# v's bias by an identity product, v copied by ScalarE, one mask by VectorE, moved fillers and maximum turns in a banded attention block

## The chip, the cores and the metric

The kernel runs on the 8 cores of one Trainium2 chip, each with its own two of the sixteen batch entries and no exchange between cores. The metric is the time on the device of the slowest core, in microseconds (us). TensorE does the matrix products (its weight loads are listed apart), VectorE and ScalarE the element-wise work and all reading of PSUM, GpSimd element-wise work in SBUF, SyncE most of the DMA issues. PSUM has eight banks of 512 f32 columns; the kernel holds them as `s_ps[0..3]` and `t_ps[0..3]`.

## The reference

x and ctx are 16 x 64 x 256 f32. Per batch entry:

- x is normalised over its last axis (256) and taken as 256 tokens of 64 channels; q, k, v = tokens times `w_in` plus `b_in`, with 8 heads of width 8.
- scores = q k / sqrt(8), only where |query - key| <= 64; softmax; times v; times `w_out` plus `b_out`.
- the result is transposed, relu, times ctx, mixed over channels by `w_ct` plus `b_ct`, and added to x.
- a second block normalises again and adds a feed-forward part: 8 experts of width 128, the best 2 by softmax of a gate, and one shared expert.

The change touches only the attention.

## The kernel before, in words

A core's two batch entries fill the 128 partitions (2 x 64 channels). 16 pairs of entry and head are done in four rounds (`ROUNDS`) of four heads (`G`); a round's four heads sit in four row groups of 32 partitions, in banks `s_ps[g]` and `t_ps[g]`. FIRST is heads 0 and 1 of a round, SECOND is heads 2 and 3. Each head has two blocks of 128 x 192 (128 queries and the 192 keys that the band can reach).

For each round r:

1. TensorE makes the scores with queries on partitions in `s_ps[g]` (`score`, L491-495), four heads beside one another in the array.
2. VectorE adds the band mask and takes each query's maximum, one instruction per head and half (`maxima`, L301-308, recorded at L304; 32 in all). Then it splits the maxima into two bf16 parts: `max_head` (L292-294) and `max_rest` (L296-299). Before, these two stand after the first and the second maximum of the next round.
3. TensorE makes the scores again, with keys on partitions, in `t_ps[g]` (`score_t`, L497-500; in the last round FIRST goes to `s_ps[0]` and `s_ps[1]`, `t_bank` L144).
4. `turn_max` (L539-547): eight products with an identity turn the maxima into rows, in columns 384 to 511 of `t_ps[0]` and `t_ps[1]` (`s_ps[3]` in the last round). ScalarE copies them into `mrow` (L197-199; VectorE in the last round, L346).
5. `less_max` (L549-559): small products subtract the maxima from the scores in PSUM. ScalarE takes the exponential of two banks at once (`exp`, L201-206).
6. GpSimd sets what lies outside the band to zero with four selects for each round and pair (L250-263). In the last round TensorE adds the mask instead (`band_t`, L522, with `bandb`).
7. `outputs(j)` (L561-576): sixteen products of exponentials and v, the row sum among them, into `pv_bank[j]`. VectorE transposes, takes reciprocals and divides (`turn_outputs`, `reciprocal`, `divide`, L310-321), and turns back.

Every engine has its own instruction list, written out by hand in the order in which it runs, with semaphores between engines. TensorE's list from L578 on: scores of round 0; v's product (L583-585); five filler products that only keep the engine busy (`keep_warm`, L586); then for r = 0 to 2 a **block 1** (scores of round r+1, FIRST, with `score_t` of round r-1, SECOND) and a **block 2** (scores of round r+1, SECOND, with `score_t` of round r, FIRST), followed by `turn_max(r)` and, for r < 2, `less_max(r, FIRST)`; then a **block 3** (`score_t` of round 2, SECOND, and round 3, FIRST) and the tail: `less_max` of round 2 for both pairs, `outputs(0)`, `band_t`, `turn_max(3)`, `outputs(1)`, and so on to `outputs(3)` and the output product.

v: TensorE's product into `t_ps[0]` (L584), then VectorE adds the bias and writes `v` (L336-339) between the maxima of head 0 and head 1 of round 0. Block 2 of r = 0 waits for that, as `t_ps[0]` is used again (L512).

DMAs, all issued by SyncE in this order: x, `early` (w_q, w_k, w_v and small things), `masks` (band and v's bias), `late` (identity, w_o, ...), ctx, and the feed-forward weights.

Of the kernel before, what the change touches and what calls it, by code (L numbers as in the profile page):

```python
# [12 lines left out]
P = 128  # L13
# [5 lines left out]
BAND = 64  # L19
# [3 lines left out]
WARM_Y = 1  # L23
RAW = 2
WARM_X, WARM_STAT, WARM_ROOT, WARM_MAX = 7, 2, 1, 5
# [4 lines left out]
PE_BAND = ROUNDS - 1  # L30
HALVED = NE - 2
# [12 lines left out]
EARLY, EARLY_N = layout((("w_q", P), ("w_k", P), ("w_v", P), ("b_q", 1), ("b_k", 1), ("of_round", ROUNDS),  # L44
                         ("b_q_round", ROUNDS)))
MASKS, MASKS_N = layout((("band", 2 * W), ("b_v", P)))
# [3 lines left out]
def build(nc, x, ctx_in, pack_early, pack_masks, pack_late, w_ffn, out):  # L50
    with ExitStack() as st:
# [3 lines left out]
        def ps(name):  # L55
# [11 lines left out]
        pv_bank = [s_ps[2], t_ps[0], t_ps[1], s_ps[3]]  # L67
# [8 lines left out]
        w_q, w_k, w_v, b_q, b_k, of_round, b_q_round = (early[:, s] for s in EARLY.values())  # L76
        band = masks[:, MASKS["band"]].rearrange("p (t w) -> p t w", t=2)
        b_v = masks[:, MASKS["b_v"]]
# [3 lines left out]
        bandb = sb("bandb", [P, 2, W], BF16)  # L82
        minus = sb("minus", [P, P], BF16)
# [38 lines left out]
            k_done q_done k_ready q0_ready q_ready v_done v_ready bandb_ready  # L122
            s_done max_done head_ready mparts_ready mt_done mrow_ready last_mrow_ready t_done exp_done band_done
# [20 lines left out]
        def t_bank(r, g):  # L144
            return s_ps[g] if r == ROUNDS - 1 and g in FIRST else t_ps[g]
# [30 lines left out]
        def _(act):  # L176
# [14 lines left out]
            act.copy(identb[:, :], ident).then_inc(S["identb_ready"], 1)  # L191
            act.wait_ge(S["x_in"], 16)
# [8 lines left out]
            def exp(r, pair):  # L201
                act.wait_ge(S["t_done"], exped(r, pair))
                ps_all = s_all if r == ROUNDS - 1 and pair == FIRST else t_all
                act.activation(pt[:, r, pair[0]:pair[1] + 1, :, :].rearrange("p g t w -> p g (t w)"),  # L204
                               ps_all[:, pair[0]:pair[1] + 1, 0:2 * W],
# [32 lines left out]
        def _(pool):  # L238
# [10 lines left out]

            for r in range(ROUNDS):  # L250
                if r == PE_BAND:
                    continue
                for pair in (FIRST, SECOND):
                    pool.wait_ge(S["exp_done"], exped(r, pair))
# [13 lines left out]
        def _(dve):  # L268
# [32 lines left out]
            def maxima(r, g):  # L301
                dve.wait_ge(S["s_done"], scored(r, g))
                for qt in range(2):
                    ins = dve.tensor_tensor_reduce(masked[:, r, g, qt, :], s_ps[g][:, W * qt:W * qt + W],  # L304
                                                   band[:, qt, :], 1.0, NEG, ALU.add, ALU.max, mx[:, r, qt, g:g + 1])
                    if g == 0 and r > 0:
                        (max_head, max_rest)[qt](r - 1)
# [158 lines left out]
        def _(pe):  # L466
# [30 lines left out]
            def score_t(r, g, kt):  # L497
                pe.matmul(t_bank(r, g)[:, W * kt:W * kt + W], k32[rows(g), P * kt:P * kt + P],  # L498
                          qm[rows(g), r, BAND * kt:BAND * kt + W], start=kt == 0, stop=False,
                          skip_group_check=True)  # L500
# [38 lines left out]
            def turn_max(r):  # L539
# [7 lines left out]
                ins.then_inc(S["mt_done"], 1)  # L547
# [228 lines left out]
```

## Time and profile before

| | us |
|---|---|
| median of 3 runs | 47.23 |
| lowest, highest | 47.06, 47.35 |
| the profiled execution | 47.34 |
| its span on the slowest core (core 6), first to last instruction | 45.5 |
| spans of the other cores | 44.3 to 45.3 |
| TensorE, VectorE, ScalarE, GpSimd busy on core 6 | 39.5, 29.8, 15.9, 11.1 |

The profiled execution's time has 1.8 us around the span. Times of instructions count from the start of the span on core 6. Engines in rows: PE is TensorE's products, PEld its weight loads, DVE VectorE, ACT ScalarE, POOL GpSimd. Ends of products are modelled; starts are recorded. An f32 product is listed as two instructions. The idle time in brackets is that of the engine before the row, with what ended it.

### The profile page before, as it was taken

How to read it: one execution, taken by the hardware profiler on the slowest of the kernel's cores; microseconds unless marked ns; L12 is line 12 of the kernel's file. 1: busy time of each engine (PE TensorE's matmuls, PEld its weight loads, DVE VectorE, ACT ScalarE, POOL GpSimd, SP SyncE). 2: the span in 40 equal slices, each digit the busy share in tenths (PEclk: the TensorE clock that was granted, in tenths of full speed). 3: DMA queues.
4: the chain of work that ended last, by engine and by line, in shares of the span. 5: the costliest groups of instructions: out<-in, count | busy, mean ns of one | idle time of the engine just before them, and what ended most of it. 6: DMA issues, size and time to landing. Idle time of an engine off the chain costs nothing.

```text
span 45.5 us, 1145 instructions; the slowest of 8 cores (44.3 to 45.5 us)
## 1 busy us (share of the span) xinstructions
PE 39.5 (87%) x415; PEld 28.4 (62%) x416; DVE 29.8 (65%) x153; ACT 15.9 (35%) x37; POOL 11.1 (24%) x33
## 2 busy tenths in 40 slices
PE   2999987999859968899998997899999999999500
PEld 1421194855537566574644796799999999898300
DVE  2006315199995997984943967706968989978920
ACT  3900008980037669439255000245143222102000
POOL 4900480000001995965960000050000000000000
PEclk9999999999999999999999999999999999999999
DMA  0396699899999895000000000000000000000012
GB/s 0 76 187 114 191 332 310 259 299 300 316 324 340 316 372 208 8 0 0 14 0 0 0 0 0 0 0 0 14 0 0 0 0 0 0 0 0 0 47 68
DMA packets 1444, 4.66 MB, mean 102 GB/s; under 512 B 160, under 2 KB 928, under 8 KB 1056
## 3 DMA queue, kind: packets, MB, share of 16 engines
q1 hardware_dynamic: 1296, 4.54, 33.6%
q10 hardware_dynamic: 144, 0.07, 0.5%
q8 instruction: 3, 0.05, 0.4%
q14 instruction: 1, 0.01, 0.0%
HBM read 4.47 MB, written 0.13 MB: 101 GB/s over the span
## 4 chain that ended last, share of the span: by engine, by line
PE 65%; DVE 9%; ACT 6%; DMA 6%; issue 5%; POOL 1%; DVEq 1%; ACTq 0%; POOLq 0%
PE s_ps L492 11%; PE s_ps L661 11%; PE t_ps L661 7%; DMA xin<-x 6%; PE t_ps L498 4%; PE t_ps L687 4%; PE s_ps L574 4%; PE t_ps L556 3%; PE t_ps L483 2%; DVE masked L304 2%; PE t_ps L469 2%; PE s_ps L687 2%; DVE acc L407 2%; ACT pt L204 2%; ACT mrow L199 2%
## 5 line engine op out<-in xcount | busy, mean ns | idle before, releaser
L304 DVE CUSTOM_DVE_ANT_0 masked<-s_ps,masks 128x192 f32<-128x192 f32 x32 | 9.7, 350 | 2.3 <-PE s_ps L492 2.3
L492 PE MATMUL s_ps<-k,qm 32*128 32x192 f32 x64 | 6.5, 342 | 0.6 <-ACT k L185 0.2
L469 PE MATMUL t_ps<-const-bfloat16-1.0 128*128 128x512 bf16 (+1 forms) x16 | 6.1, 537 | 0.9 <-PEq L770 0.8
L498 PE MATMUL t_ps<-qm,k 32*128 32x192 f32 x56 | 6.4, 346 | 0.1
L258 POOL TENSOR_SCALAR_AFFINE_SELECT pt<-pt 128x128 f32<-128x128 f32 (+1 forms) x12 | 4.2, 354 | 9.3 <-ACT pt L204 9.3
L204 ACT ACTIVATE pt<-t_ps 128x768 f32<-128x768 f32 x7 | 5.6, 811 | 2.4 <-PE t_ps L556 2.4
L492 PEld LDWEIGHTS s_ps<-k,qm 32*128 32x128 f32 x64 | 4.7, 184 | 2.2 <-issue 1.5
L661 PE MATMUL s_ps<-xn2T,wffn 128*128 128x128 f32 x32 | 4.8, 279 | 0.0
L661 PEld LDWEIGHTS s_ps<-xn2T,wffn 128*128 128x128 f32 x32 | 4.5, 191 | 0.5 <-issue 0.2
L469 PEld LDWEIGHTS t_ps<-const-bfloat16-1.0 128*128 128x128 bf16 x17 | 1.9, 120 | 4.4 <-issue 2.2
L498 PEld LDWEIGHTS t_ps<-qm,k 32*128 32x128 f32 x56 | 4.4, 184 | 0.3 <-issue 0.3
L260 POOL TENSOR_SCALAR_AFFINE_SELECT pt<-pt 128x256 f32<-128x256 f32 (+1 forms) x12 | 4.2, 350 | 0.0
L230 ACT ACTIVATE th<-s_ps 128x128 f32<-128x128 f32 x7 | 1.9, 276 | 5.3 <-PE s_ps L661 5.3
L661 PE MATMUL t_ps<-xn2T,wffn 128*128 128x128 f32 x24 | 3.7, 275 | 0.0
L241 POOL TENSOR_TENSOR rs<-ve,mhalf 128x1 f32<-128x1 f32 x2 | 1.1, 564 | 8.6 <-DVE ve L280 8.6
L661 PEld LDWEIGHTS t_ps<-xn2T,wffn 128*128 128x128 f32 x24 | 3.2, 192 | 0.0
L556 PE MATMUL t_ps<-mrow,minus 2*128 2x192 bf16 x28 | 2.1, 243 | 1.0 <-ACT mrow L199 1.0
L304 DVE DVE_READ_ACCUMULATOR2_ANT mx<- 128x1 f32 x32 | 2.6, 80 | 0.0
L687 PE MATMUL t_ps<-wffn,g 128*128 128x256 f32 x8 | 2.5, 390 | 0.0
L199 ACT CAST mrow<-t_ps 128x256 bf16<-128x256 f32 x3 | 1.1, 372 | 3.7 <-PE t_ps L545 3.7
L687 PE MATMUL s_ps<-wffn,g 128*128 128x256 f32 x8 | 2.2, 380 | 0.0
L374 DVE SCALAR_TENSOR_TENSOR u<-th,s_ps 128x128 f32<-128x128 f32 x7 | 2.0, 281 | 0.3 <-ACT th L230 0.3
(115 smaller groups left out, 67.7 us busy)
## 6 DMA issues: line engine op xcount, KB each, us to landing
wffn<-w_ffn SPq DMA_DIRECT2D x3, 1152.0 KB, 12.0
masks<-pack_masks SPq DMA_DIRECT2D x1, 256.0 KB, 4.8
late<-pack_late SPq DMA_DIRECT2D x1, 205.0 KB, 5.4
early<-pack_early SPq DMA_DIRECT2D x1, 197.0 KB, 3.5
xin<-x SPq DMA_DIRECT2D x1, 128.0 KB, 2.9
ctx<-ctx_in SPq DMA_DIRECT2D x1, 128.0 KB, 5.3
out<-acc ACTq DMA_DIRECT2D x1, 64.0 KB, 1.6
out<-acc SPq DMA_DIRECT2D x1, 64.0 KB, 1.6
```

What stands on the lines that cost most here:

```text
L199: act.copy(mrow[:, r, :].rearrange("p (t q) -> p t q", t=2), turned(r)).then_inc(S["mrow_ready"], 1)
L204: act.activation(pt[:, r, pair[0]:pair[1] + 1, :, :].rearrange("p g t w -> p g (t w)"), ps_all[:, pair[0]:pair[1] + 1, 0:2 * W], ACT.Exp, ...
L258: pool.affine_select(out=low, in_=low, compare_op=ALU.is_ge, fill=0.0, base=BAND - BAND * kt, pattern=[[0, 2], [1, edge]], channel_multipl ...
L260: ins = pool.affine_select(out=high, in_=high, compare_op=ALU.is_ge, fill=0.0, base=BAND + BAND * kt - edge, pattern=[[0, 2], [-1, W - edge]],
L304: ins = dve.tensor_tensor_reduce(masked[:, r, g, qt, :], s_ps[g][:, W * qt:W * qt + W], band[:, qt, :], 1.0, NEG, ALU.add, ALU.max, mx[:, ...
L374: dve.scalar_tensor_tensor(out=u[:, i, :], in0=th[:, i, :], scalar=1.0, in1=hs[:, i, :] if i < RAW else hidden_slot(i)[0], op0=ALU.add, op ...
L469: pe.matmul(bank[:, 0:width], ones, ones_row[:, 0:width], start=True, stop=True)
L492: ins = pe.matmul(s_ps[g][:, W * qt:W * qt + W], qm[rows(g), r, P * qt:P * qt + P], k32[rows(g), BAND * qt:BAND * qt + W], start=True, sto ...
L498: pe.matmul(t_bank(r, g)[:, W * kt:W * kt + W], k32[rows(g), P * kt:P * kt + P], qm[rows(g), r, BAND * kt:BAND * kt + W], start=kt == 0, s ...
L556: ins = pe.matmul(t_bank(r, g)[:, W * kt:W * kt + W], minus[32 * g:32 * g + 2, :], mrow[32 * g:32 * g + 2, r, BAND * kt:BAND * kt + W], st ...
L661: return pe.matmul((h1, h3)[n], wffn[:, e, (2 * n + c) * P:(2 * n + c + 1) * P], xt[:, c, :], start=(c == 0), stop=(c == 1))
L687: pe.matmul(down_slot(i), g_[:, i, :], wffn[:, ORDER[i], 4 * P:], start=True, stop=True).then_inc(S["down_done"], 1)
```

## The change

- v's weights move from the first packed input (`early`) to the second (`masks`).
- v's bias is added by TensorE: after v's products, one f32 product of the identity with the bias, 256 columns, into the same bank. TensorE waits for `masks` ahead of v's products and for `late` ahead of this one. ScalarE then copies v from PSUM (after the copy to `identb`), and VectorE's addition goes.
- Fillers: five after v become one; one is added after round 1's FIRST scores and two (in `t_ps[3]`) after block 2 of r = 0.
- Block 2: the maximum turns stand between its two halves. The copy to `mrow` waits for the end of the block. `less_max(r, FIRST)` comes right after for all of r = 0 to 2; for r = 2 `outputs(0)` stands ahead of it, and block 3 waits for the maxima of head 2 of round 3.
- VectorE: `max_head(r)` right after the round's last maximum, `max_rest(r)` after the first maximum of the next round.
- `outputs(0)` goes to `s_ps[0]`; the last round's FIRST scores go to `s_ps[1]` and `s_ps[2]`. The output product waits until VectorE has read `s_ps[0]`.
- The mask of round 2, SECOND is VectorE's: one minimum of two heads' exponentials (128 x 768) with a tile `inside` that GpSimd makes early (3e38 in the band, 0 outside). It stands after the division of output 0, ahead of the transpose of output 1. GpSimd's four selects for it go.

```diff
+WARM_SCORES, WARM_ROWS = 1, 2
-WARM_X, WARM_STAT, WARM_ROOT, WARM_MAX = 7, 2, 1, 5
+WARM_X, WARM_STAT, WARM_ROOT, WARM_MAX = 7, 2, 1, 1
+DVE_BAND = (ROUNDS - 2, SECOND)
...
-EARLY, EARLY_N = layout((("w_q", P), ("w_k", P), ("w_v", P), ("b_q", 1), ("b_k", 1), ("of_round", ROUNDS),
+EARLY, EARLY_N = layout((("w_q", P), ("w_k", P), ("b_q", 1), ("b_k", 1), ("of_round", ROUNDS),
-MASKS, MASKS_N = layout((("band", 2 * W), ("b_v", P)))
+MASKS, MASKS_N = layout((("w_v", P), ("band", 2 * W), ("b_v", P)))
...
-        pv_bank = [s_ps[2], t_ps[0], t_ps[1], s_ps[3]]
+        pv_bank = [s_ps[0], t_ps[0], t_ps[1], s_ps[3]]
...
+        inside = sb("inside", [P, 2, W])
...
-            return s_ps[g] if r == ROUNDS - 1 and g in FIRST else t_ps[g]
+            return s_ps[1 + g] if r == ROUNDS - 1 and g in FIRST else t_ps[g]
...
+            act.wait_ge(S["fill_ready"], 2)
+            act.wait_ge(S["v_done"], 1)
+            act.copy(v[:, :, :, :, 0:D].rearrange("p a b h d -> p a (b h) d"),
+                     v_ps[:, 0:2 * P].rearrange("p (a n d) -> p a n d", a=2, d=D)).then_inc(S["v_ready"], 1)
...
-                ps_all = s_all if r == ROUNDS - 1 and pair == FIRST else t_all
+                ps_all = s_all[:, 1:3] if r == ROUNDS - 1 and pair == FIRST else t_all[:, pair[0]:pair[1] + 1]
-                               ps_all[:, pair[0]:pair[1] + 1, 0:2 * W],
+                               ps_all[:, :, 0:2 * W],
...
+            pool.wait_ge(S["masks_in"], 16)
+            pool.tensor_scalar(inside[:, :, :], band, -NEG, None, ALU.add).then_inc(S["inside_ready"], 1)
+
+                    if (r, pair) == DVE_BAND:
+                        continue
...
-                    if g == 0 and r > 0:
-                        (max_head, max_rest)[qt](r - 1)
+                    if g == 0 and qt == 0 and r > 0:
+                        max_rest(r - 1)
...
-                    if r == 0 and g == 0:
-                        dve.wait_ge(S["v_done"], 1)
-                        dve.tensor_tensor(v[:, :, :, :, 0:D].rearrange("p a b h d -> p a (b h) d"),
-                                          v_ps[:, 0:2 * P].rearrange("p (a n d) -> p a n d", a=2, d=D),
-                                          b_v.rearrange("p (n d) -> p n d", d=D).unsqueeze(1).to_broadcast([P, 2, NB * H, D]),
-                                          ALU.add).then_inc(S["v_ready"], 1)
-            max_head(ROUNDS - 1)
+                max_head(r)
-            for j in range(ROUNDS):
+
+            def band_last():
+                dve.wait_ge(S["inside_ready"], 1)
+                dve.wait_ge(S["exp_done"], exped(*DVE_BAND))
+                r, (lo, hi) = DVE_BAND
+                part = pt[:, r, lo:hi + 1, :, :].rearrange("p g t w -> p g (t w)")
+                dve.tensor_tensor(part, part, inside[:, :, :].rearrange("p t w -> p (t w)").unsqueeze(1).to_broadcast([P, 2, 2 * W]),
+                                  ALU.min).then_inc(S["last_band_done"], 1)
+
+            turn_outputs(0)
+            dve.wait_ge(S["mt_done"], ROUNDS)
+            dve.tensor_copy(mrow[:, ROUNDS - 1, :].rearrange("p (t q) -> p t q", t=2),
+                            turned(ROUNDS - 1)).then_inc(S["last_mrow_ready"], 1)
+            reciprocal(0)
+            divide(0)
+            band_last()
+            for j in range(1, ROUNDS):
-                if j == 0:
-                    dve.wait_ge(S["mt_done"], ROUNDS)
-                    dve.tensor_copy(mrow[:, ROUNDS - 1, :].rearrange("p (t q) -> p t q", t=2),
-                                    turned(ROUNDS - 1)).then_inc(S["last_mrow_ready"], 1)
...
-                ins.then_inc(S["mt_done"], 1)
+                if r == ROUNDS - 1:
+                    ins.then_inc(S["mt_done"], 1)
...
-                    pe.wait_ge(S["max_done"], maxed(last, 2))
+                    pe.wait_ge(S["max_done"], maxed(last, 0))
-                    pe.wait_ge(S["band_done"], 2 * (j + 1))
+                    pe.wait_ge(S["band_done"], min(2 * (j + 1), 2 * DVE_BAND[0] + 1))
+                    if j == DVE_BAND[0]:
+                        pe.wait_ge(S["last_band_done"], 1)
...
                 for qt in range(2):
                     for g in pair:
                         score(0, g, qt)
+            pe.wait_ge(S["masks_in"], 16)
             for kt in range(2):
-                ins = pe.matmul(v_ps[:, P * kt:P * kt + P], xn[:, P * kt:P * kt + P], w_v, start=True, stop=True)
-            ins.then_inc(S["v_done"], 1)
+                pe.matmul(v_ps[:, P * kt:P * kt + P], xn[:, P * kt:P * kt + P], w_v, start=kt == 0, stop=False,
+                          skip_group_check=True)
+            pe.wait_ge(S["late_in"], 16)
+            pe.matmul(v_ps[:, 0:2 * P].rearrange("p (a n) -> p a n", a=2), ident, b_v.unsqueeze(1).to_broadcast([P, 2, P]),
+                      start=False, stop=True, skip_group_check=True).then_inc(S["v_done"], 1)
             keep_warm(WARM_MAX, t_ps[1])
             pe.wait_ge(S["minus_ready"], 1)
             for r in range(last):
                 wait_scores(r + 1, FIRST)
                 if r == 0:
                     scores(1, FIRST)
+                    keep_warm(WARM_SCORES, t_ps[1])
                 else:
                     wait_scores_t(r - 1, SECOND)
                     both(r + 1, FIRST, r - 1, SECOND)
                     less_max(r - 1, SECOND)
                 wait_scores(r + 1, SECOND)
                 wait_scores_t(r, FIRST)
-                both(r + 1, SECOND, r, FIRST)
-                turn_max(r)
-                if r + 1 < last:
-                    less_max(r, FIRST)
+
+                for n in range(2):
+                    for g in SECOND:
+                        score(r + 1, g, n)
+                    for g in FIRST:
+                        ins = score_t(r, g, n)
+                    if n == 0:
+                        turn_max(r)
+                ins.then_inc(S["mt_done"], 1)
+                if r == 0:
+                    keep_warm(WARM_ROWS, t_ps[3])
+                if r + 1 == last:
+                    outputs(0)
+                less_max(r, FIRST)
             wait_scores_t(last - 1, SECOND)
-            pe.wait_ge(S["max_done"], maxed(last, FIRST[1]))
+            pe.wait_ge(S["max_done"], maxed(last, 2))
             for kt in range(2):
                 for g in SECOND:
                     score_t(last - 1, g, kt)
                 for g in FIRST:
                     score_t(last, g, kt)
-            less_max(last - 1, FIRST)
             less_max(last - 1, SECOND)
-            outputs(0)
             pe.wait_ge(S["bandb_ready"], 1)
             band_t(FIRST)
             turn_max(last)
...
+            pe.wait_ge(S["o1_ready"], 1)
```

## Rows read from the trace of the kernel before

**Rows 1.** Cores view: span of a core and mean granted TensorE clock
```profile
core 4: 45.3 us, clock 1.000
core 6: 45.5 us, clock 1.000
```

**Rows 2.** Waits of core 4: total us, times, longest
```profile
PEld t_ps L483 <- DMA early<-pack_early: 0.6, 1, 0.6
```

**Rows 3.** Chain that ended last, share of the span by engine
```profile
PE 65%; DVE 9%; ACT 6%; DMA 6%; issue 5%; POOL 1%; DVEq 1%; ACTq 0%; POOLq 0%
```

**Rows 4.** Windows, core 6: us, busy PE, PEld, DVE, ACT, POOL, granted clock, DMA
```profile
11.72:14.69 2.97, 2.48 (x48) 1.74 (x49) 2.51 (x19) 1.18 (x2) 0.07 (x1) 1.00 1.02 335
17.66:20.78 3.12, 2.98 (x64) 2.06 (x65) 2.65 (x20) 1.78 (x3) 2.40 (x8) 1.00 0.07 20
```

**Rows 5.** Timeline, start of the maxima: start us, us, engine, line, operation, count
```profile
9.33 1.25 PE L469 MATMUL t_ps<-const-bfloat16-1.0 128*128 128x512 bf16 x5
...
9.53 0.42 DVE L336 TENSOR_TENSOR v<-t_ps,masks 128x256 f32<-128x256 f32 x1
...
10.15 0.35 DVE L304 CUSTOM_DVE_ANT_0 masked<-s_ps,masks 128x192 f32<-128x192 f32 x1
...
10.65 1.50 PE L492 MATMUL s_ps<-k,qm 32*128 32x192 f32 x10
...
11.26 0.35 DVE L304 CUSTOM_DVE_ANT_0 masked<-s_ps,masks 128x192 f32<-128x192 f32 x1
```

**Rows 6.** Timeline of TensorE, block 2 of r = 0 and its turns
```profile
11.72 0.43 PE L492 MATMUL s_ps<-k,qm 32*128 32x192 f32 x2
...
12.00 0.33 PE L498 MATMUL t_ps<-qm,k 32*128 32x192 f32 x2
...
12.33 0.33 PE L498 MATMUL t_ps<-qm,k 32*128 32x192 f32 x2
12.58 0.29 PE L545 MATMUL t_ps<-identb,mparts 128*32 128x128 bf16 x8
```

**Rows 7.** Timeline, from the turns of r = 0 to the next block 2
```profile
12.93 0.37 ACT L199 CAST mrow<-t_ps 128x256 bf16<-128x256 f32 x1 [2.81 <-PE t_ps L545]
...
13.36 0.34 PE L556 MATMUL t_ps<-mrow,minus 2*128 2x192 bf16 x4 [0.48 <-ACT mrow L199]
...
14.69 0.43 PE L492 MATMUL s_ps<-k,qm 32*128 32x192 f32 x2
```

**Rows 8.** Timeline of TensorE, block 3 and the tail
```profile
18.96 0.43 PE L498 MATMUL t_ps<-qm,k 32*128 32x192 f32 x2
...
19.69 0.38 PE L556 MATMUL t_ps<-mrow,minus 2*128 2x192 bf16 x8
19.99 0.86 PE L574 MATMUL s_ps<-pt,v 128*32 128x192 f32 x16
20.78 0.50 PE L524 MATMUL s_ps<-bandb,identb 128*128 128x384 bf16 x2
```

**Rows 9.** Timeline, what stands around output 2
```profile
19.57 0.34 DVE L304 CUSTOM_DVE_ANT_0 masked<-s_ps,masks 128x192 f32<-128x192 f32 x1
...
19.96 0.18 DVE L294 CAST mparts<-mx 128x8 bf16<-128x8 f32 x1
...
22.13 0.23 DVE L320 TENSOR_TENSOR o<-o,rden 128x64 f32<-128x64 f32 x1
22.27 0.44 DVE L312 STREAM_TRANSPOSE o<-t_ps 128x256 f32<-128x256 f32 x1
...
22.99 0.32 DVE L320 TENSOR_TENSOR o<-o,rden 128x64 f32<-128x64 f32 x1
...
23.65 0.48 PEld L574 LDWEIGHTS t_ps<-pt,v 128*32 128x32 f32 x16 [0.16 <-POOL pt L260]
...
23.76 0.81 ACT L204 ACTIVATE pt<-t_ps 128x768 f32<-128x768 f32 x1 [0.48 <-PE t_ps L556]
...
24.57 0.45 DVE L312 STREAM_TRANSPOSE o<-t_ps 128x256 f32<-128x256 f32 x1 [1.27 <-PE t_ps L574]
```

More of the change, by code:

```diff
@@ L75, in build @@
         ctx = sb("ctx", [P, T])
-        w_q, w_k, w_v, b_q, b_k, of_round, b_q_round = (early[:, s] for s in EARLY.values())
+        w_q, w_k, b_q, b_k, of_round, b_q_round = (early[:, s] for s in EARLY.values())
         band = masks[:, MASKS["band"]].rearrange("p (t w) -> p t w", t=2)
-        b_v = masks[:, MASKS["b_v"]]
+        w_v, b_v = masks[:, MASKS["w_v"]], masks[:, MASKS["b_v"]]
         ident, w_o, w_ct, b_o, b_ct, iota = (late[:, LATE[n]] for n in ("ident", "w_o", "w_ct", "b_o", "b_ct", "iota"))
@@ L121, in build @@
             fill_ready minus_ready identb_ready tiny_ready stat1_done mv1_done ve1_done mhalf_ready rs1_done xn_ready
-            k_done q_done k_ready q0_ready q_ready v_done v_ready bandb_ready
-            s_done max_done head_ready mparts_ready mt_done mrow_ready last_mrow_ready t_done exp_done band_done
+            k_done q_done k_ready q0_ready q_ready v_done v_ready bandb_ready inside_ready
+            s_done max_done head_ready mparts_ready mt_done mrow_ready last_mrow_ready t_done exp_done band_done last_band_done
             pv_done o1_ready rden_ready o2_ready oT_ready o_done xb_ready xmid_ready y_ready x2_done
@@ L497, in score_t @@
             def score_t(r, g, kt):
-                pe.matmul(t_bank(r, g)[:, W * kt:W * kt + W], k32[rows(g), P * kt:P * kt + P],
-                          qm[rows(g), r, BAND * kt:BAND * kt + W], start=kt == 0, stop=False,
-                          skip_group_check=True)
+                return pe.matmul(t_bank(r, g)[:, W * kt:W * kt + W], k32[rows(g), P * kt:P * kt + P],
+                                 qm[rows(g), r, BAND * kt:BAND * kt + W], start=kt == 0, stop=False,
+                                 skip_group_check=True)
             def wait_scores(r, pair):
@@ L582, in _ @@
                         score(0, g, qt)
+            pe.wait_ge(S["masks_in"], 16)
             for kt in range(2):
-                ins = pe.matmul(v_ps[:, P * kt:P * kt + P], xn[:, P * kt:P * kt + P], w_v, start=True, stop=True)
-            ins.then_inc(S["v_done"], 1)
+                pe.matmul(v_ps[:, P * kt:P * kt + P], xn[:, P * kt:P * kt + P], w_v, start=kt == 0, stop=False,
+                          skip_group_check=True)
+            pe.wait_ge(S["late_in"], 16)
+            pe.matmul(v_ps[:, 0:2 * P].rearrange("p (a n) -> p a n", a=2), ident, b_v.unsqueeze(1).to_broadcast([P, 2, P]),
+                      start=False, stop=True, skip_group_check=True).then_inc(S["v_done"], 1)
             keep_warm(WARM_MAX, t_ps[1])
@@ L737 @@
     w_qk, b_qk, rows_of = w_qk.reshape(2, P, P), b_qk.reshape(2, P, 1), rows_of.reshape(P, ROUNDS)
-    early = {"w_q": w_qk[0], "w_k": w_qk[1], "w_v": twice(w_in[2 * C:].T), "b_q": b_qk[0], "b_k": b_qk[1], "of_round": rows_of,
+    early = {"w_q": w_qk[0], "w_k": w_qk[1], "b_q": b_qk[0], "b_k": b_qk[1], "of_round": rows_of,
              "b_q_round": np.where(rows_of > 0, b_qk[0], 0.0)}
@@ L748 @@
     band = np.stack([np.where(np.abs(P * t + row - BAND * t - col) <= BAND, 0.0, NEG) for t in range(2)], axis=1)
-    masks = {"band": band.reshape(P, 2 * W), "b_v": np.broadcast_to(np.tile(b_in[2 * C:], NB), (P, P))}
+    masks = {"w_v": twice(w_in[2 * C:].T), "band": band.reshape(P, 2 * W), "b_v": np.broadcast_to(np.tile(b_in[2 * C:], NB), (P, P))}
     late = {"ident": np.eye(P), "w_o": w_o.reshape(P, P), "b_o": np.tile(b_out, 2).reshape(P, 1), "w_ct": twice(w_ct), "b_ct": np.tile(b_ct, 2).reshape(P, 1),
```

## The prediction, made before the changed kernel was run

> **What bounds the kernel now.** I read the cores first, since the slowest sets the time. Core 6 has a span of 45.5 us, core 4 45.3, both at a clock of 1.000 [rows 1]; the profiled execution took 47.34, 1.8 more than the span, against a median of 47.23. Sums below are shifts of the profiled execution and are put on the median. A measurement of this kernel can tell about 1%, 0.47 us, from no change.
>
> The chain that ended last shows TensorE with 65% [rows 3]. It doesn't show whether TensorE works or waits for a round trip, so I cut the attention into stretches from one block 2 to the next [rows 4]. A round lasts 2.97 us; TensorE is busy for 2.48 of it, VectorE for 2.51. Neither is full. The timeline shows what closes the round: block 2 starts at 11.72, the turns at 12.58, ScalarE's copy of the rows at 12.93, `less_max` of FIRST at 13.36, and the next block 2 at 14.69, 1.33 later; in these 1.33 lie block 1 on TensorE and FIRST's exponential on ScalarE [rows 6, 7]. So a round is 1.64 us from block 2's start over turns and copy to `less_max`, and 1.33 back. VectorE sets only the first start: until then TensorE waits for maxima. From block 3 on TensorE runs nearly without a gap: 2.98 busy of 3.12 [rows 4]. What follows the last exponential at 23.76 is not touched, so the result is the shift of that instruction.
>
> **The first part: v off VectorE.** v's addition stands at 9.53 for 0.42 between maxima. Maxima follow one another every 0.28; across the addition the fourth starts at 10.15 where it would start at about 9.74. So the fourth and the eighth maximum move by 0.41: to 9.74 and 10.85 [rows 5]. Round 1's FIRST scores started at 10.65, 0.50 after the fourth maximum's start; they move to 10.24. TensorE must be free by then: v's products are issued by 9.33, where the fillers begin. The bias product isn't in the trace. It has 256 columns in f32, so two instructions; an f32 instruction of 192 columns takes 0.16 [rows 6], so one of 256 takes 0.21 and the product 0.43. Its bounds are 0.21 (one instruction) and 0.86 (twice the estimate). I take 0.43, and one filler of 0.22 after it (five lie in 1.25, the last 0.38 long): 9.98. Up to 0.69 it is hidden under the maxima; at 0.86 it costs 0.17 here.
>
> ScalarE's copy of v is 128x256 from PSUM like the copy of the rows, 0.37 [rows 7], or up to VectorE's 0.42; it ends near 10.5, while block 2 needs it at 11.3. The copies behind it on ScalarE move by as much, and its next urgent work is the row copy at 12.9, so up to 1 us there is free.
>
> Block 2 of r = 0 waits for the eighth maximum: 11.72 less 11.26 is 0.46, so the gate opens at 10.85 + 0.46 = 11.31. But the new filler ahead of it is in the way. A pair of heads' four scores are four steps as in a block, whose last products start 0.61 after the first [rows 6]; the filler starts after a change from the 32-row tiles to the whole array. That change is in the rows: block 2's last products start at 12.33, the turns at 12.58, 0.25 later, where a step inside takes 0.16 (from 12.00, third step, to 12.33, last). So a change costs 0.09 over the streaming. The filler starts at 10.24 + 0.60 + 0.25 = 11.09, streams 0.22, changes back 0.09: block 2 starts at 11.40, not 11.31. **Gain at its start: 0.32** (bounds: 0.41 if the change back is free, 0.15 if the bias product is at its upper bound).
>
> The two fillers in `t_ps[3]` after this block take 0.44 and lie in the wait for the row copy, which lasts 0.48 of TensorE's time [rows 7]; cost 0 (0.1 if they end late).
>
> **The second part: turns inside block 2.** They don't shorten the path: the row copy now waits for the block's end instead of the turns' end. Before, from block 2's start: last products at 0.61, turns at 0.86, end at 12.58 + 0.29 - 11.72 = 1.15. After: the last products of the first half start at 0.28 (12.00), the turns at 0.28 + 0.25 = 0.53, their last one 0.07 later (0.29 less the 0.22 of one), then 0.05 of streaming and 0.09 for the change back: 0.74. The second half starts like the first, 0.24 to its second step and 0.05 to its last products: 1.03, and ends 0.33 later: 1.36 [rows 6]. **Cost 0.21 per round.** The trace has no turn between two halves; the bounds are -0.14 (both changes and the slow first step gone: last products at 0.68, end 1.01) and 0.30 (the change back as dear as the 0.25 to the turns, less 0.05 + 0.09, on top). I take 0.21, since the change to the turns is a row and only the way back is assumed alike.
>
> The Trainium skill, "TensorEngine Tiling (Array Packing)", section Key Properties, says: "Mode switching requires drain". The 0.25 against 0.16 above is such a drain on the way in; the way out isn't shown in any row. By the rule both ways cost and the sum is the forecast's; were there none, it would be that of the second rival below.
>
> Are the turns' inputs there? `max_head` right behind the last maximum starts 0.39 after it (19.57 to 19.96 [rows 9]) instead of under the next one. For r = 0: 10.85 + 0.39 = 11.24, next maximum 11.32, `max_rest` 11.60 to 11.79, and 0.1 for the semaphore: 11.89, against turns at 11.40 + 0.53 = 11.93. Just in time; in later rounds the first maximum starts ahead of block 2, so there is room. SECOND's scores come at 1.36 instead of 0.94 after the start, so VectorE waits about 0.25 per round there; its last maximum then lets the next block 2 go at 1.40 + 3 x 0.28 + 0.46 = 2.70, before the 3.18 of a round: hidden.
>
> So block 2 of r = 1 starts at -0.32 + 0.21, of r = 2 at **-0.32 + 0.42 = +0.10**.
>
> **The third part: the tail, from block 2 of r = 2.** Before, `band_t` started 20.78 - 17.66 = 3.12 later, with `outputs(0)` behind block 3 and about 0.1 of waiting ahead of block 3 [rows 4, 8]. After: last products of block 2 at 1.03; `outputs(0)` at 1.28; it takes 20.78 - 19.99 = 0.79 with the change behind it: 2.07; four `less_max` products 0.17: 2.24; block 3 to its `less_max`, 19.69 - 18.96 = 0.73: 2.97; these four, 0.27: 3.24. **Cost 0.12**: the turns' 0.21 and a second group of `less_max`, less the wait that goes. The new wait of block 3, for head 2 of round 3, opens at 1.40 + 0.28 + 0.5 = 2.18, before 2.24; at most 0.1 if late. The row copy at 1.40 to 1.77 is hidden under `outputs(0)`. Everything from `band_t` to the last `less_max` keeps its length. **Sum: +0.10 + 0.12 = +0.22.**
>
> **VectorE's minimum.** GpSimd let go of output 2 at the latest possible moment: TensorE's weight load idled 0.16 for it [rows 9]. Now VectorE does it after the division of output 0, which ended at 22.36, so from 22.58. Its time: 128x192 took 0.35 and 128x256 0.42, so 0.07 for 64 columns; 768 columns give 0.42 + 0.56 = 0.98 (bounds 0.81, ScalarE's time for the same shape, and 1.62, twice that). It ends at 23.56, and output 2 can start at 23.65 + 0.22 = 23.87. Transpose and division of output 1 follow, 22.27 to 23.31 before, 1.04 long, so to 24.60; output 2's transpose is due at 24.57 + 0.22 = 24.79. Cost 0. GpSimd's `inside` runs while it is otherwise idle. The wait for output 0's transpose ahead of the output product was met 3 us earlier: 0.
>
> **The split of the DMAs.** The first packed input shrinks by a third. Core 4 waited up to 0.6 for it [rows 2], core 6 did not; there x comes late. So at most core 4 gains, and it isn't the slowest: 0.
>
> Forecast: 47.34 + 0.22 = 47.56 by the profiled execution, **47.45** on the median.
>
> **The rivals.**
>
> 1. *Changing tiles inside the block costs nothing extra* but the turns still take their streaming: 0.21 less in each of three blocks. Sum +0.22 - 0.63 = -0.41: 46.82, 0.9% faster. For it: only the way into the turns is a row. Against: that row shows 0.09 over the streaming, and the slow first step (0.24) after every start.
> 2. *The turns vanish inside the block*: -0.14 for each instead of +0.21, 3 x 0.35 less: +0.22 - 1.05 = -0.83: 46.40. This would be what the edit could give at best. Against: the same row, and that the array is full with four tiles at work.
> 3. *VectorE becomes the bound in the tail* (slower). If the minimum takes 1.62, it ends at 24.20, output 2 starts at 24.30 instead of 23.87, and output 1's division ends at 25.24 instead of before 24.79: output 2's transpose is 0.45 late, and output 3's, 0.95 behind it, about 0.43. Total +0.65: 47.88. It decides from a minimum longer than 1.17. For it: two f32 inputs over 768 columns beside GpSimd's selects; against: the slope of the two rows.
> 4. *TensorE loses the first gain*: the bias product or the filler late, +0.2 more than forecast: 47.65.
>
> **How the numbers follow.** Forecast 0.60, its own range 47.2 to 47.65 (the gain between 0.15 and 0.41, the cost per block 0.15 to 0.25, and 0.1 between measurements). Rival 1: 0.14. Rival 2: 0.10. Rival 3: 0.08. Rival 4: 0.05, and 0.03 for the rest of slower. The range leaves out rival 2 and half of rival 3's upper side: 46.75 to 47.8. Faster by over 1% (below 46.76) is rival 2 and a part of rival 1: 0.13. Slower by over 1% (above 47.70): rival 3 and a part of 4: 0.11. Within 1%: 0.76.
>
> **What would show it.** In the changed profile the addition of v is gone from VectorE and block 2 of r = 0 starts 0.3 earlier, with a filler right before it. Between the halves of block 2 there is a gap on both sides of the turns; from the block's start to the row copy it is 1.40 instead of 1.21. Rounds last about 3.18 instead of 2.97. The minimum takes about 1.0 and ends before output 2 is due. The forecast is wrong if rounds stay at 2.97 or get shorter, if the minimum takes over 1.2, or if the gain at the start is lost.

## The result and the profile after

The changed kernel takes 47.81 us (median of 4, 47.48 to 47.87), the one before 47.14 (46.74 to 47.35): ratio 1.0128, 95% interval 1.0078 to 1.0178. A second measurement, with medians of 47.64 and 47.28, gave 1.0094 (1.0057 to 1.0130). The change makes the kernel about 1% slower. The forecast was 47.45, +0.22, with 47.8 as the upper end: the direction came out, but the medians lie 0.67 apart, three times the forecast shift, and 47.81 stands at the very edge of the range. Executions in which a core's clock was held down for long are left out of all comparisons, so some kernels below have few runs.

The cores view comes first again (span and granted clock of each core):

```profile
core 0: 45.9 us, clock 0.997
core 1: 44.8 us, clock 1.000
core 2: 45.6 us, clock 1.000
core 3: 45.1 us, clock 1.000
core 4: 45.7 us, clock 1.000
```

Cores start at different times, as x arrives at different times, so I take VectorE's first maximum as zero (8.11 on core 0, 7.81 on core 1). From there to the last instruction it was 36.61 to 36.65 us on all eight cores before. After, five cores take 36.95 to 36.97, but core 0 takes 37.80, core 4 37.79 and core 2 37.51. There are two effects: 0.35 on every core, and a further 0.54 to 0.83 on three.

**The 0.35.** The timeline of core 0, around the first block 2 (start, length, engine, line, operation; L510 scores, L516 `score_t`, L563 turns, L487 fillers, L575 `less_max`); it answers to [rows 5 to 7]:

```profile
8.11 0.36 DVE L316 CUSTOM_DVE_ANT_0 masked<-s_ps,masks 128x192 f32<-128x192 f32 x1 [1.39 <-PE s_ps L510]
...
8.54 0.60 PE L609 MATMUL t_ps<-masks,late 128*128 128x256 f32 x2
8.97 0.38 PE L487 MATMUL t_ps<-const-bfloat16-1.0 128*128 128x512 bf16 x1
...
10.63 0.43 PE L510 MATMUL s_ps<-k,qm 32*128 32x192 f32 x2 [0.25 <-issue]
...
10.91 0.33 PE L516 MATMUL t_ps<-qm,k 32*128 32x192 f32 x2
11.17 0.29 PE L563 MATMUL t_ps<-identb,mparts 128*32 128x128 bf16 x8
11.39 0.43 PE L510 MATMUL s_ps<-k,qm 32*128 32x192 f32 x2
...
11.67 0.33 PE L516 MATMUL t_ps<-qm,k 32*128 32x192 f32 x2
11.93 0.61 PE L487 MATMUL t_ps<-const-bfloat16-1.0 128*128 128x512 bf16 x2
12.55 0.34 PE L575 MATMUL t_ps<-mrow,minus 2*128 2x192 bf16 x4
...
13.88 0.43 PE L510 MATMUL s_ps<-k,qm 32*128 32x192 f32 x2
```

Block 2 starts 2.52 behind the first maximum instead of 11.72 - 8.90 = 2.82: the gain of v is there, 0.30. The bias product starts at 8.54 and the filler behind it at 8.97, 0.43 later. Inside the block the turns start at 0.54 and the second half at 0.76. From the last start of one kind of tile to the first of the other it is 0.25 on the way in and 0.15 on the way back, 0.09 more than a step without a change in both cases: the way back costs what the way in does. The next block 2 comes 3.25 later, not 2.97. The row copy, on ScalarE:

```profile
12.12 0.37 ACT L206 CAST mrow<-t_ps 128x256 bf16<-128x256 f32 x1 [1.71 <-PE t_ps L516]
...
15.37 0.37 ACT L206 CAST mrow<-t_ps 128x256 bf16<-128x256 f32 x1 [0.65 <-PE t_ps L516]
```

It starts 1.49 behind the start of the block, where it was 1.21: 0.21 later as the products that it waits for end at 1.37 instead of 1.15 (worked out: 1.36), and another 0.07, as it starts 0.12 behind that end (11.67 + 0.33 = 12.00) and not 0.05. The ends of products are modelled, so the split of the 0.28 is less sure than the 0.28 itself. Two rounds cost 0.56, more than the 0.30 gained, and 0.08 comes in the tail.

**The stalls.** TensorE on core 0, from the last products of block 3 to the band product:

```profile
19.91 0.33 PE L516 MATMUL s_ps<-qm,k 32*128 32x192 f32 x2
20.04 0.33 PE L575 MATMUL t_ps<-mrow,minus 2*128 2x192 bf16 x3
20.97 0.24 PE L575 MATMUL t_ps<-mrow,minus 2*128 2x192 bf16 x1 [0.61 <-issue]
21.14 0.34 PE L542 MATMUL s_ps<-bandb,identb 128*128 128x384 bf16 x1
```

and on core 1:

```profile
19.73 0.36 PE L575 MATMUL t_ps<-mrow,minus 2*128 2x192 bf16 x4
20.03 0.34 PE L542 MATMUL s_ps<-bandb,identb 128*128 128x384 bf16 x1
```

Between the third and the fourth of four equal products TensorE waits, for nothing that the profile knows ("issue"). No semaphore stands there. The DMA view has a queue of kind "instruction". Core 0, window 18.6 to 19.0, then 19.61 to 21, in which the stall lies and no queue moves anything (columns: packets, MB, share of the DMA engines):

```profile
q8 instruction: 1, 0.02, 15.1%
q1 hardware_dynamic: 2, 0.01, 5.6%
...
DMA packets 0, 0.00 MB, mean 0 GB/s; under 512 B 0, under 2 KB 0, under 8 KB 0
```

On core 7, which doesn't stall, the packet comes earlier, while the weights (queue 1) still move, window 17.4 to 17.5:

```profile
q1 hardware_dynamic: 6, 0.05, 109.0%
q8 instruction: 1, 0.02, 57.0%
```

On core 0 one packet of 16 KB on queue 8 runs from 18.62 to 19.59. TensorE goes on at 20.97, 1.38 behind its end. Cores 2 and 4 give 1.37 and 1.44. The five others have the packet early enough. With the same 1.38, the eight cores before had it 10.8 to 11.7 behind the first maximum and came to it at 11.9. The profile doesn't say whose instructions queue 8 brings. That they are TensorE's follows from the place: on every stalled core, here and in the experiments, TensorE stops ahead of its 443rd or 444th recorded instruction, whether that is a `less_max` product or, in two kernels with two fewer instructions ahead of it, the band product.

The metric feels only a part of the stalls. In this execution core 0 has the longest span, 45.9 us, but core 7, without a stall and with a late first maximum (8.76), has 45.7.

VectorE's minimum and the copy of v are where they should be:

```profile
9.23 0.37 ACT L197 COPY v<-t_ps 128x256 f32<-128x256 f32 x1 [0.71 <-PE t_ps L609]
...
22.63 0.95 DVE L354 TENSOR_TENSOR pt<-pt,inside 128x768 f32<-128x768 f32 x1
```

### The profile page after: what moved, and what is told of

The parts are those of the page before. It is cut to its first block, busy times and chain, and to the rows that moved or that the text cites. A ratio compares the mean times of both kernels' runs of the same rounds, so it can differ in the third digit from the quotient of the medians.

```text
span 45.9 us, 1147 instructions; the slowest of 8 cores (44.8 to 45.9 us)
## 1 busy us (share of the span) xinstructions
PE 39.5 (86%) x415; PEld 28.2 (61%) x417; DVE 30.6 (67%) x153; ACT 16.4 (36%) x38; POOL 11.0 (24%) x30
## 4 chain that ended last, share of the span: by engine, by line
PE 69%; issue 6%; DVE 6%; ACT 5%; DMA 5%; POOL 1%; DVEq 1%; ACTq 0%; POOLq 0%
PE s_ps L510 14%; PE s_ps L696 11%; PE t_ps L696 7%; DMA xin<-x 5%; PE t_ps L575 4%; PE t_ps L722 4%; PE t_ps L516 4%; PE s_ps L595 4%; PE s_ps L722 2%; DVE acc L425 2%; ACT pt L211 2%; PE t_ps L487 2%; PE t_ps L678 2%; PE t_ps L501 2%; PE t_ps L563 1%
## 5 line engine op out<-in xcount | busy, mean ns | idle before, releaser
L510 PE MATMUL s_ps<-k,qm 32*128 32x192 f32 x64 | 7.3, 352 | 0.7 <-issue 0.3
L516 PE MATMUL t_ps<-qm,k 32*128 32x192 f32 x56 | 7.2, 358 | 0.0
L487 PE MATMUL t_ps<-const-bfloat16-1.0 128*128 128x512 bf16 (+1 forms) x14 | 5.3, 535 | 0.8 <-PEq L805 0.8
L510 PEld LDWEIGHTS s_ps<-k,qm 32*128 32x128 f32 x64 | 4.5, 183 | 2.4 <-issue 1.3
L270 POOL TENSOR_SCALAR_AFFINE_SELECT pt<-pt 128x128 f32<-128x128 f32 (+1 forms) x10 | 3.5, 349 | 8.1 <-ACT pt L211 8.1
L516 PEld LDWEIGHTS t_ps<-qm,k 32*128 32x128 f32 x56 | 4.3, 183 | 0.0
L487 PEld LDWEIGHTS t_ps<-const-bfloat16-1.0 128*128 128x128 bf16 x16 | 1.8, 123 | 4.0 <-issue 2.9
L575 PE MATMUL t_ps<-mrow,minus 2*128 2x192 bf16 x28 | 2.6, 244 | 1.2 <-issue 0.6
L272 POOL TENSOR_SCALAR_AFFINE_SELECT pt<-pt 128x256 f32<-128x256 f32 (+1 forms) x10 | 3.5, 348 | 0.0
L575 PEld LDWEIGHTS t_ps<-mrow,minus 2*128 2x128 bf16 x28 | 1.1, 93 | 2.1 <-ACT mrow L206 1.6
```

The source lines that it names most:

```text
L270: pool.affine_select(out=low, in_=low, compare_op=ALU.is_ge, fill=0.0, base=BAND - BAND * kt, pattern=[[0, 2], [1, edge]], channel_multipl ...
L272: ins = pool.affine_select(out=high, in_=high, compare_op=ALU.is_ge, fill=0.0, base=BAND + BAND * kt - edge, pattern=[[0, 2], [-1, W - edge]],
L487: pe.matmul(bank[:, 0:width], ones, ones_row[:, 0:width], start=True, stop=True)
L510: ins = pe.matmul(s_ps[g][:, W * qt:W * qt + W], qm[rows(g), r, P * qt:P * qt + P], k32[rows(g), BAND * qt:BAND * qt + W], start=True, sto ...
L516: return pe.matmul(t_bank(r, g)[:, W * kt:W * kt + W], k32[rows(g), P * kt:P * kt + P], qm[rows(g), r, BAND * kt:BAND * kt + W], start=kt ...
L575: ins = pe.matmul(t_bank(r, g)[:, W * kt:W * kt + W], minus[32 * g:32 * g + 2, :], mrow[32 * g:32 * g + 2, r, BAND * kt:BAND * kt + W], st ...
```

## The experiments

In what follows, and in the expectations, **A** is the path through the turns and the row copy, and **B** the explanation of the stalls: a block of TensorE's instructions, the packet on queue 8, comes late because it stands behind the feed-forward weights. "To the end" is always from the first maximum.

**Turns behind block 2 again.**

```diff
-                for n in range(2):
-                    for g in SECOND:
-                        score(r + 1, g, n)
-                    for g in FIRST:
-                        ins = score_t(r, g, n)
-                    if n == 0:
-                        turn_max(r)
-                ins.then_inc(S["mt_done"], 1)
+                both(r + 1, SECOND, r, FIRST)
+                turn_max(r)
```

> The changed kernel, with the maximum turns behind block 2 again (released by the turns' last product); all else stays. Theory A (path): from block 2's start to the row copy it goes from 1.48 to about 1.21 us, and a round from 3.25 to 2.97, as before the change. TensorE would reach the band product of the last round's first scores 11.6 us after the first maximum instead of 12.2. Theory B (code fetch): TensorE can't pass about its 443rd instruction until the block of instructions on queue 8 has come, 1.4 us after that packet's end, which lies 11.0 to 12.9 us behind the first maximum in the changed kernel. Then on most cores a new stall stands there, of 0.3 to 1.2 us, and the time is within 0.2 us of the changed kernel's though each round is 0.28 shorter. If only A holds, the time is about 0.5 us below the changed kernel's and below before's too (ratio to before about 0.99).

Measured: 46.89 us (three runs, 46.75 to 46.97), beside 47.60 for the changed kernel with only its packing of inputs undone (below) on the same chip; two runs of the kernel before gave 46.93 and 47.21 there. Block 2 follows block 2 in 2.97. The row copies of core 0 (first maximum 7.66):

```profile
11.39 0.37 ACT L206 CAST mrow<-t_ps 128x256 bf16<-128x256 f32 x1 [1.43 <-PE t_ps L563]
...
14.36 0.37 ACT L206 CAST mrow<-t_ps 128x256 bf16<-128x256 f32 x1 [0.37 <-PE t_ps L563]
```

A holds in full, but what it saves is partly taken again at the instruction block. TensorE on core 4:

```profile
18.64 0.33 PE L574 MATMUL t_ps<-mrow,minus 2*128 2x192 bf16 x3
19.49 0.24 PE L574 MATMUL t_ps<-mrow,minus 2*128 2x192 bf16 x1 [0.53 <-issue]
19.66 0.50 PE L542 MATMUL s_ps<-bandb,identb 128*128 128x384 bf16 x2
```

Five cores stall between the same two products (0.49 to 0.77 from one product to the next), one by 0.2 without a gap over 0.4; the end comes at 36.00 to 36.74. My expectation that B would swallow the gain to within 0.2 us of the changed kernel was wrong: the time is 0.7 below the 47.60, as the packets came earlier here (at 16.6 to 17.7 instead of 17.5 to 18.6).

**Third weight group late.** The feed-forward weights come in three DMAs; the third now waits until the third exponential is done.

```diff
             for n, (lo, hi) in enumerate(WGROUPS):
+                if n == 2:
+                    sp.wait_ge(S["exp_done"], 3)
```

> The changed kernel, with the third group of feed-forward weights issued only when the third exponential is done (near 17 us), so that the instruction block doesn't stand behind it. Theory B: the packet on queue 8 starts earlier than 17.4 us on every core, no core shows a stall among the less_max products ahead of the band product, and all cores take 36.97 us from the first maximum to the end: ratio to before about 1.007 (the change's own cost of 0.35). If the stall has another cause (the clock, a semaphore, contention with the masks), it stays on some cores and the ratio is about 1.013. If the weights come too late, the first product of the feed-forward part waits and the span grows by more than 1 us.

Measured: 47.59 us, and no core stalls; 36.96 to 37.05 to the end. The DMA view of core 0, window 14.8 to 14.9, where the weights' queue has paused:

```profile
q8 instruction: 1, 0.02, 73.8%
q1 hardware_dynamic: 1, 0.00, 0.6%
```

The packet starts at 14.4 to 15.2 on all cores, 3 us earlier. Only the time at which the third group is issued was changed, so it is shown that this group makes the packet late and that the stalls go with the late packet. That the packet stands in line behind the weights, and isn't merely asked for later, is the reading that fits both kernels: on core 0 it starts when the weights' packets run out, at 18.6 in the changed kernel and at 14.9 here.

**Both edits together.**

> Both edits of the other two runs: turns behind block 2, third weight group late. Theory A with B: rounds of 2.97 us and no stall, so first maximum to end is 36.97 less two or three times 0.27, 36.2 to 36.4, against 36.62 before the change: ratio to before about 0.992. If turns inside the block cost nothing on the path, it is the same as with the late group alone, about 1.007.

Measured: 46.71 us, 35.98 to 36.15 to the end on all cores, rounds of 2.97. TensorE of core 0 without the stall:

```profile
18.91 0.35 PE L576 MATMUL t_ps<-mrow,minus 2*128 2x192 bf16 x4
19.20 0.50 PE L544 MATMUL s_ps<-bandb,identb 128*128 128x384 bf16 x2
```

With the late group on both sides, the turns' place alone moves the band product from 12.22 to 11.25 behind the first maximum: 0.56 up to block 2 of r = 2 (9.02 to 8.46) and 0.41 from there (3.20 to 2.79). I had expected 36.2 to 36.4 to the end; the 0.41 is what I had too low. Block 2 of r = 2 and `outputs(0)` on core 0, first in this run, then in the changed kernel:

```profile
16.41 0.43 PE L512 MATMUL s_ps<-k,qm 32*128 32x192 f32 x2
...
17.39 0.82 PE L596 MATMUL s_ps<-pt,v 128*32 128x192 f32 x16
```

```profile
17.13 0.43 PE L510 MATMUL s_ps<-k,qm 32*128 32x192 f32 x2
...
18.43 0.86 PE L595 MATMUL s_ps<-pt,v 128*32 128x192 f32 x16
```

`outputs(0)` starts 0.98 behind the block's start with the turns behind it and 1.30 with the turns inside. It has the same tiles (128*32) as the turns, so right behind them it needs no change of tiles. Before the change the stretch from block 2 of r = 2 to the band product was 3.12, so the new order of the tail gains 0.33 once the turns are out of the block.

**v's weights back in the first input.**

```diff
-EARLY, EARLY_N = layout((("w_q", P), ("w_k", P), ("b_q", 1), ("b_k", 1), ("of_round", ROUNDS),
+EARLY, EARLY_N = layout((("w_q", P), ("w_k", P), ("w_v", P), ("b_q", 1), ("b_k", 1), ("of_round", ROUNDS),
...
-MASKS, MASKS_N = layout((("w_v", P), ("band", 2 * W), ("b_v", P)))
+MASKS, MASKS_N = layout((("band", 2 * W), ("b_v", P)))
```

> The changed kernel, with v's weights back in the first packed input. If the repacking is what makes the instruction block late (a median start 9.75 us behind the first maximum instead of 9.0), the packet on queue 8 comes 0.5 to 0.8 us earlier and no core stalls: ratio to before about 1.007. If the block is late for another reason, stalls stay on some cores: about 1.013. The first products don't change but on a core that waits for the first input (up to 0.3 us later there).

Measured: 47.60 us. The packets start at 17.4 to 18.35, as in the changed kernel, and core 6 stalls by 0.53. The repacking isn't what makes the block late.

**The turns, with VectorE's new order of the maxima, put into the kernel before.**

```diff
-                both(r + 1, SECOND, r, FIRST)
-                turn_max(r)
+                for n in range(2):
+                    for g in SECOND:
+                        score(r + 1, g, n)
+                    for g in FIRST:
+                        ins = score_t(r, g, n)
+                    if n == 0:
+                        turn_max(r)
+                ins.then_inc(S["mt_done"], 1)
...
-                    if g == 0 and r > 0:
-                        (max_head, max_rest)[qt](r - 1)
+                    if g == 0 and qt == 0 and r > 0:
+                        max_rest(r - 1)
...
+                max_head(r)
```

> The kernel before, with the maximum turns inside block 2 and VectorE's head of the maxima right behind the round's last one; v, fillers, masks and the tail stay as before. Theory A: a round goes from 2.97 to 3.25 us (0.21 for two changes of the tiles instead of one and the slow first step of the second half, and 0.06 as the block's last score signals the row copy later than the turns did); the row copy starts 1.48 behind block 2 instead of 1.21; in all about 0.75 us slower, ratio to before near 1.016, and TensorE arrives at the instruction block so late that no core stalls. Rival: the turns inside cost only together with the other edits (VectorE's earlier start); then a round stays at 2.97 and the ratio is 1.00.

Measured in two runs: 47.34 and 47.49, ratio 1.0033 (0.9933 to 1.0133), which doesn't tell 0 from 1%. The trace does: block 2 starts 2.82, 6.07 and 9.32 behind the first maximum, rounds of 3.25, with v still on VectorE. TensorE and ScalarE of core 1:

```profile
10.49 0.43 PE L498 MATMUL t_ps<-qm,k 32*128 32x192 f32 x2
...
11.01 0.30 PE L545 MATMUL t_ps<-identb,mparts 128*32 128x128 bf16 x8
...
11.52 0.33 PE L498 MATMUL t_ps<-qm,k 32*128 32x192 f32 x2
...
11.96 0.37 ACT L199 CAST mrow<-t_ps 128x256 bf16<-128x256 f32 x1 [3.09 <-PE t_ps L498]
```

VectorE's order can't be what lengthens the round, as the two kernels above with the turns behind the block have it too and keep 2.97. To the end it takes 37.09 to 37.12 where no stall comes, 0.48 more than before, and not the 0.75 that I had expected: from block 2 of r = 2 to the band product it is 3.04 instead of 3.12. There the row copy isn't waited for (`less_max` of round 2 stands behind block 3), and TensorE had idled ahead of block 3 anyway. And three cores do stall, by up to 1.06, against "no core stalls": their packets come at 18.4 to 19.1. (Core 7, with a granted clock of 0.866 here, isn't counted.)

**Third weight group late in the kernel before**, by the same two lines as above.

> The kernel before, with the third weight group issued when the third exponential is done. Theory B: before the change the instruction block came 10.8 to 11.7 us behind the first maximum and was used at 11.9, so an earlier block gains nothing: 36.62 from the first maximum to the end on every core, packet on queue 8 before 15.5 us, ratio 1.00. If weights traffic cost the kernel before something else, the ratio is below 0.995.

Measured in one run: 47.13, with 36.61 to 36.74 to the end, packets at 13.7 to 14.7. Nothing gained, as expected: the kernel before came to its instruction block just after that was there.

**Without the filler ahead of block 2.**

```diff
-WARM_SCORES, WARM_ROWS = 1, 2
+WARM_SCORES, WARM_ROWS = 0, 2
```

> The changed kernel without the filler ahead of the first block 2. Theory: the filler holds TensorE past the eighth maximum, by 0.09; without it block 2 starts 2.43 instead of 2.52 us behind the first maximum and, where no instruction stall comes, the end is 0.05 to 0.09 earlier (the turns may then wait for the maxima's second part). If VectorE sets that start, 2.52 stays. Stalls for the instruction block may be on some cores as in the changed kernel.

Measured in one run: 47.47. Block 2 starts at 2.41, 0.11 earlier; 36.84 to 36.92 to the end on four cores. Two cores stall at the band product and two more by 0.09.

**Round 2's SECOND mask on GpSimd again.**

```diff
-                    if (r, pair) == DVE_BAND:
-                        continue
...
-                    pe.wait_ge(S["band_done"], min(2 * (j + 1), 2 * DVE_BAND[0] + 1))
-                    if j == DVE_BAND[0]:
-                        pe.wait_ge(S["last_band_done"], 1)
+                    pe.wait_ge(S["band_done"], 2 * (j + 1))
...
-            band_last()
```

> The changed kernel with round 2's SECOND mask made by GpSimd again, VectorE's minimum gone. Theory: neither is on the path; output 2's weights start 15.1 us behind the first maximum where VectorE does it, and GpSimd would be done at about 14.9 to 15.1, so the end stays at 36.97 (36.95 to 37.15) on cores without a stall. If VectorE's minimum had gained something, the end comes over 0.2 later; if it had cost something, it comes earlier.

Measured in one run: 47.66; 36.96 to 37.10 on seven cores, 37.77 on one with the stall. In this one run the mask's place costs and gains nothing.

**The changed kernel and the late group once more, and the best version** (turns behind, group late, no filler), side by side on one chip:

> The changed kernel unaltered, for a second measurement beside the two that follow. Theory A with B: 36.97 us from the first maximum to the end on cores without a stall, rounds of 3.25, a stall of 0.1 to 0.9 ahead of the band product on one to four cores, ratio to before 1.008 to 1.015.

> The changed kernel with the third weight group late, a second time and with more rounds. Theory B: no stall on any core; the ratio to before lies 0.003 to 0.008 under that of the changed kernel beside it, at about 1.007. If the stalls cost the slowest core nothing (because its start is what makes it slow), the two ratios are equal.

> Turns behind block 2, third weight group late, and no filler ahead of the first block 2. Theory: first maximum to the first block 2 in 2.41 us, rounds of 2.97, no stall, and 35.9 us to the end on every core (36.62 before, 36.0 to 36.15 with the filler): ratio to before 0.985 to 0.99. If the filler was needed to keep the clock, the granted clock falls below 1.000 on most cores and the time doesn't follow.

| kernel | us | ratio to before, 95% | to the end |
|---|---|---|---|
| before | 47.28 | 1 | 36.61 to 36.65 (its first profile) |
| changed | 47.64 | 1.0094 (1.0057 to 1.0130) | 36.96 to 37.51 |
| late group | 47.59 | 1.0063 (1.0034 to 1.0091) | 36.96 to 37.09 |
| best version | 46.58 | 0.9856 (0.9809 to 0.9904) | 35.90 to 36.14 |

The stalls stand on three cores of the changed kernel (0.26 to 0.54) and on none with the late group. In the metric they cost about 0.003 here, and as the two intervals overlap, even that isn't shown: they lengthen a core's span by up to 0.54, but the slowest core counts, and the largest fell on one whose first maximum was early (7.78). The best version beats both kernels. The page of its core 0, first lines (the longest span is that of core 6, 44.7):

```profile
span 43.9 us, 1147 instructions; the slowest of 8 cores (43.8 to 44.7 us)
## 1 busy us (share of the span) xinstructions
PE 38.8 (88%) x416; PEld 28.1 (64%) x416; DVE 30.3 (69%) x153; ACT 16.3 (37%) x38; POOL 11.0 (25%) x30
```

The granted clock is 0.989 to 0.997 on five cores, most of them, which was my sign that the filler was needed. Single cores show such values in other runs too, and the time fell as forecast (0.985 to 0.99), so the sign was wrong; whether the missing filler has a part in the clock is open.

## Why the prediction was right or wrong

- *First part, v off VectorE*: -0.32 worked out, -0.30 measured. The bias product took 0.43, as estimated, and the new filler cost 0.11 against 0.09: right.
- *Second part, turns inside block 2*: direction and mechanism right, the term mis-sized. Cost per round 0.21 worked out, 0.28 measured. The products' end was right (1.36 worked out, 1.37 in the rows), and the way back, which no row had shown, costs as much as the way in; what the term left out is that the row copy starts 0.12 behind the block's last product and 0.05 behind the turns' last one. The block's end also releases the scores' semaphores. The Trainium skill, "TensorE: Matmul & The Clock Gate", section "The cost: per-tile semaphore tail", gives 26 ns for each increment as they are written one behind another; two more would be 0.05 as an estimate from that figure, near the 0.07 seen. No run here took them away, so that cause is argued and not shown.
- *Third part, the tail*: +0.12 worked out, +0.08 measured (band product 3.20 behind block 2 instead of 3.12). The stations were right, `outputs(0)` at 1.28 worked out and 1.30 measured, the band product at 3.24 and 3.20. What the prediction said they are made of was not: it put the turns' share at 0.21, and the run with the turns behind the block shows 0.41, against 0.33 that the new order gains. The net number hid that the new tail is a gain of its own.
- *The sum* along the path: +0.22 forecast, +0.35 measured: 0.14 more from the two rounds, 0.02 more from the smaller gain at the start, and 0.04 less from the tail. What is left of the 0.67 between the medians isn't taken apart: the stalls have a part in it, but in the second measurement the medians lie only 0.36 apart, with stalls too. The range reached up to 47.8 for the sake of a slow minimum on VectorE, which didn't come; that it nearly held 47.81 is luck.
- *VectorE's minimum*: 0.98 worked out, 0.95 measured, cost 0: right, and the one run with GpSimd agrees.
- *What no step had*: the instruction block, a term put at nothing without a reason. The prediction read the chain, the waits and the timeline of before, and not the line "q8 instruction" of its DMA view. Before the change, the block was in place only 0.2 to 1.1 us ahead of TensorE. The Trainium skill, "Runtime: NRT & Kernel Launch", section "Instruction fetch mechanics", says that instructions come in blocks of 16 KiB by the engine's own queue and that the cost is "mostly hidden". The trace agrees on the size (16 KB), and shows the hiding gone: up to 0.83 us in the changed kernel, 1.06 in the kernel before with the turns inside.
- *The rivals*: 1 and 2 (turns free or vanishing) fell, as rounds of 3.25 in two kernels show. The prediction ties "no drain" to rival 2, but a change of tiles that costs nothing while the turns keep their streaming is rival 1; and its bound of -0.14 is lower than its own description: with both changes and the slow first step gone its steps add up to about -0.05 (0.28 + 0.16 + 0.07 + 0.05 + 0.16 + 0.05 + 0.33 - 1.15). 3 fell, with a minimum of 0.95 against 1.62. 4 fell too, as block 2 starts 0.30 earlier. The chance of slower by over 1%, 0.11, was too small: the two measurements lie at 1.3% and 0.9%, by the mis-sized term and the stalls together; the stalls were in none of the cases.

Open: why the instruction packet comes 0.4 to 0.8 us later with the turns inside (by the median of the cores). With the third weight group late it starts 6.65 to 6.8 behind the first maximum in one run and 6.65 to 7.3 in the other (turns inside), and 5.5 to 6.6, on one core 7.2, with the turns behind; so the request itself seems to depend on where TensorE is. Which instruction makes it wasn't found.

## What to carry to other kernels

Work put between two halves of a stream of small tiled products pays a change of tiles twice, and whoever waits for it now waits for the stream's end: put it there only if something else than that wait closes the round. If it must go somewhere, put it beside work with the same tiles. Large prefetches can delay an engine's own instructions, here by 3 us; hold back what isn't needed for long, and look at the instruction queue's packets beside the point where "issue" stands between two like products. When an early gain doesn't reach the end, line up the traces at the first event that doesn't depend on the inputs' arrival.

## What the runs showed of the hardware

- TensorE goes on 1.37 to 1.44 us behind the end of a 16 KB instruction packet that it waits for (three cores of the changed kernel; 1.2 to 1.45 in the other kernels that stall), and in the changed kernel the packet took 0.91 to 0.97 us.
- The packet was held up by the weights' last third, which was issued before 5 us and first used near 30: it started 3 us earlier once that third was issued later.
- From the last start in tiles of 32*128 to the first start in tiles of 128*32 it is 0.25 us, and 0.15 on the way back, where a step without a change takes 0.16 and 0.05.
- The minimum of 128 x 768 f32 from two SBUF tensors takes VectorE 0.95 us.
